# Expert order inverted with one-hot products and tiles gathered by token, in place of a scatter

### What does this kernel compute?

```python
x1 = L1_attn(xn)          # Green's function features, fast weights, feed-forward
x2 = L1_ffn(xn)           # 8 experts, top 2 of each token
x  = x + x1 + x2

# in L1_attn, for each sequence: forward and backward continued fraction, 512 complex steps
a_i = d_i - 1.0 / a_(i-1)

# in L1_ffn, for each token
_, top_k_idx = top_k(logits, 2)
act = gelu(x @ gate0[e]) * (x @ gate1[e])
out = sum over the 2 experts e of weight[e] * (act @ linear[e])
```

### What was edited?

`xs` now holds the normalised tokens in their own order (4096 rows), stored by SyncE in the middle phase, and is no longer zeroed. At the end of the middle phase the order is inverted: for each slot, its token is found. A slot number is split in tile and row; VectorE compares both with a ramp, which gives one-hot tiles, in 8 chunks of 8 token tiles of 128; ScalarE and GpSimd multiply the tile part by the two parts of the token number; TensorE sums in PSUM over all 64. In the expert phase GpSimd gathers the 128 rows of a tile by `token_of` with one indirect DMA for each trip, once the tile before has been transposed. Its additions of `bbk` to `y_all` come between gathers. The continued fraction, and the number of its steps ahead and beside a trip, stay the same.

```diff
-                    for name in ("xe", "xs"):
-                        rows = T[name].shape[0] // B
-                        sp.dma_start(T[name][ds(b * rows, rows), :].rearrange("(p r) d -> p (r d)", p=P),
-                                     zeros[:, 0:rows // P * D]).then_inc(dram_zeroed, 16)
+                    sp.dma_start(T["xe"][ds(b * N, N), :].rearrange("(p r) d -> p (r d)", p=P), zeros[:, 0:N // P * D]).then_inc(dram_zeroed, 16)
...
+        row_no = sb("row_no", [P, P])
+        col_no = sb("col_no", [P, NS])
+        t_no = sb("t_no", [P, NT])
+        p_no = sb("p_no", [P, 1])
+        place_i = sb("place_i", [P, 2, NT], I32)
+        row_of_slot, tile_of_slot = sb("row_of_slot", [P, 2, NT]), sb("tile_of_slot", [P, 2, NT])
+        in_row = y[:, :, :].rearrange("p j d -> p (j d)").bitcast(BF16).rearrange("p (k g n) -> p k g n", k=2, n=P)
+        ids = spare[:, 0:2 * GR * NS].bitcast(BF16).rearrange("p (k g h n) -> p k g h n", k=2, g=GR, h=2)
+        in_tile = spare[:, 2 * GR * NS:4 * GR * NS].rearrange("p (k g n) -> p k g n", k=2, n=NS)
+        idp = sb("idp", [P, NS])
...
+        chunks = [(k, t) for k in range(2) for t in range(0, NT, GR)]
...
+                with sp.Fori(0, B) as b:
+                    sp.wait_ge(y_kept, b + 2)
+                    sp.dma_start(T["xs"][ds(b * N, N), :].rearrange("(j p) d -> p j d", p=P), y_all[:, ds(b * J, J), :]).then_inc(yd_out, 16)
...
+                for n, (k, t) in enumerate(chunks):
+                    pool.wait_ge(eq_ready, n + 1)
+                    if n >= 2:
+                        pool.wait_ge(ids_done, n - 1)
+                    nc.gpsimd.tensor_tensor(ids[:, n % 2, :, 1, :], in_tile[:, n % 2, :, :], last_dim(t_no[:, t:t + GR], NS), ALU.mult).then_inc(high_ready, 1)
...
+                for n in range(len(chunks)):
+                    act.wait_ge(eq_ready, n + 1)
+                    if n >= 2:
+                        act.wait_ge(ids_done, n - 1)
+                    A(ids[:, n % 2, :, 0, :], in_tile[:, n % 2, :, :], ACT.Copy, scale=p_no[:, 0:1]).then_inc(low_ready, 1)
+                    if n == 0:
+                        turned_rows()
...
+                for n in range(len(chunks)):
+                    pe.wait_ge(row_ready, n + 1)
+                    pe.wait_ge(low_ready, n + 1)
+                    pe.wait_ge(high_ready, n + 1)
+                    for i in range(GR):
+                        mm = M(lgp[:, 0:2 * NS], in_row[:, n % 2, i, :], ids[:, n % 2, i, :, :].rearrange("p k n -> p (k n)"),
+                               start=(n + i == 0), stop=(n + i == len(chunks) + GR - 2))
+                    mm.then_inc(ids_done, 1)
...
+                ve.wait_ge(slots_ready, 2)
+                link(V.tensor_scalar(place_i[:, :, :], slot1[:, :, :], P - 1, None, ALU.bitwise_and))
+                link(V.tensor_copy(row_of_slot[:, :, :], place_i[:, :, :]))
+                link(V.tensor_tensor(tile_of_slot[:, :, :], small[:, 6:8, :], row_of_slot[:, :, :], ALU.subtract))
+                link(V.tensor_scalar(tile_of_slot[:, :, :], tile_of_slot[:, :, :], 1.0 / P, None, ALU.mult))
+                ve.wait_ge(y_kept, B + 1)
+                for n, (k, t) in enumerate(chunks):
+                    if n >= 2:
+                        ve.wait_ge(ids_done, n - 1)
+                    V.tensor_tensor(in_tile[:, n % 2, :, :], last_dim(tile_of_slot[:, k, t:t + GR], NS), mid_dim(col_no[:, :], GR), ALU.is_equal).then_inc(eq_ready, 1)
+                    V.tensor_tensor(in_row[:, n % 2, :, :], last_dim(row_of_slot[:, k, t:t + GR], P), mid_dim(row_no[:, :], GR), ALU.is_equal).then_inc(row_ready, 1)
                 link(V.tensor_tensor(tcmp[:, :, :], last_dim(tile_no[0:1, :], E), mid_dim(base[0:1, 2, :], NS), ALU.is_ge))
                 link(V.tensor_reduce(tile_no[0:1, :], tcmp[:, :, :], AX.X, ALU.add))
                 link(V.tensor_scalar(tile_expert[0:1, 0:NS], tile_no[0:1, :], float(E - 1), None, ALU.min))
+                ve.wait_ge(ids_done, len(chunks))
+                link(V.tensor_scalar(idp[:, :], lgp[:, NS:2 * NS], float(P), None, ALU.mult))
+                link(V.tensor_tensor(token_of[:, 0:NS], lgp[:, 0:NS], idp[:, :], ALU.add))
...
-                sp.wait_ge(scattered, 16 * 2 * NT)
-                load(0)
-
-                sp.wait_ge(tx_done, 1)
-                load(1)
-                sp.wait_ge(tx_done, 2)
-                load(2)
-                with sp.Fori(0, NS - 3) as k:
+                with sp.Fori(0, NS) as k:
                     store(k)
-                    sp.wait_ge(tx_done, k + 3)
-                    load(k + 3)
-                for i in range(NS - 3, NS):
-                    store(i)
...
-                for t in range(NT):
-                    for k in range(2):
-                        nc.gpsimd.indirect_dma_start(
-                            out=T["xs"], out_offset=bass.IndirectOffsetOnAxis(ap=slot1[:, k, t:t + 1], axis=0),
-                            in_=y_all[:, t, :], in_offset=None, bounds_check=NS * P - 1, oob_is_err=False,
-                        ).then_inc(scattered, 16)
                 pool.wait_ge(b_in, 16)
-                pool.wait_ge(scattered, 16 * 2 * NT)
-                with pool.Fori(0, B) as b:
-                    own = y_all[:, ds(b * J, J), :]
-                    nc.gpsimd.tensor_tensor(own, own, mid_dim(bbk[:, :], J), ALU.add).then_inc(b_added, 1)
+                for i in range(NS):
+                    if i:
+                        pool.wait_ge(tx_done, i)
+                    nc.gpsimd.indirect_dma_start(
+                        out=xt[:, :], out_offset=None, in_=T["xs"], in_offset=bass.IndirectOffsetOnAxis(ap=token_of[:, i:i + 1], axis=0),
+                        bounds_check=B * N - 1, oob_is_err=False).then_inc(xs_loaded, 16)
+                    if 4 <= i < 4 + B:
+                        own = y_all[:, (i - 4) * J:(i - 3) * J, :]
+                        nc.gpsimd.tensor_tensor(own, own, mid_dim(bbk[:, :], J), ALU.add).then_inc(b_added, 1)
...
-    for name, rows in (("xe", tokens), ("ye", tokens), ("xs", rows2), ("ys", rows2 - P)):
+    for name, rows in (("xe", tokens), ("ye", tokens), ("xs", tokens), ("ys", rows2 - P)):
```

More of the change, by code:

```diff
@@ L129, in build_program @@
         sb("slot1", [P, 2, NT], I32)
+        sb("token_of", [P, T["ys"].shape[0] // P], I32)
         sb("weight1", [P, 2, NT])
-        sb("tile_expert", [1, T["xs"].shape[0] // P], I32)
+        sb("tile_expert", [1, T["ys"].shape[0] // P], I32)
         sb("anti", [P, P])
@@ L303, in _ @@
                 pool.wait_ge(slots_ready, 1)
-                pool.wait_ge(dram_zeroed, 16 * 2 * B)
+                pool.wait_ge(dram_zeroed, 16 * B)
                 for t in range(NT):
@@ L1095, in phase_middle @@
     x_all, y_all, ident, ones, strict, mhalf = (G[n] for n in ("x_all", "y_all", "ident", "ones", "strict", "mhalf"))
-    slot1, weight1, tile_expert = (G[n] for n in ("slot1", "weight1", "tile_expert"))
+    slot1, weight1, tile_expert, token_of = (G[n] for n in ("slot1", "weight1", "tile_expert", "token_of"))
+    GR = 8
     dcol, ccol, gate, lin, decay_mask = (G[n] for n in ("dcol", "ccol", "gate", "lin", "decay_mask"))
@@ L1154, in phase_middle @@
         rows_done, rows_ready, rows_out = sem("rows_done"), sem("rows_ready"), sem("rows_out")
-        v_step, p_step, x1_out = sem("v3_step"), sem("p3_step"), sem("x1_out")
+        v_step, p_step, x1_out, yd_out = sem("v3_step"), sem("p3_step"), sem("x1_out"), sem("yd_out")
+        row_ready, eq_ready, low_ready, high_ready, ids_done = sem("row_ready"), sem("eq_ready"), sem("low3_ready"), sem("high3_ready"), sem("ids_done")
+        chunks = [(k, t) for k in range(2) for t in range(0, NT, GR)]
         NW = C * 4 + 3
@@ L1181, in _ @@
                 sp.wait_ge(rows_out, 48)
+                sp.wait_ge(yd_out, 16 * B)
                 sp.wait_ge(x1_out, 16)
@@ L1195, in _ @@
                                         base=0, pattern=[[1, N]], channel_multiplier=-1).then_inc(c_ready, 1)
-                for tile, pattern, first in ((pref, [[-1, E]], E), (steps128, [[P, NT]], 0), (tile_no, [[1, NS]], 0)):
-                    nc.gpsimd.iota(tile[:, :], pattern=pattern, base=first, channel_multiplier=0,
+                for tile, pattern, first, down in ((pref, [[-1, E]], E, 0), (steps128, [[P, NT]], 0, 0), (tile_no, [[1, NS]], 0, 0),
+                                                   (row_no, [[1, P]], 0, 0), (col_no, [[1, NS]], 0, 0), (t_no, [[1, NT]], 0, 0), (p_no, [[0, 1]], 0, 1)):
+                    nc.gpsimd.iota(tile[:, :], pattern=pattern, base=first, channel_multiplier=down,
                                    allow_small_or_imprecise_dtypes=True).then_inc(c_ready, 1)
@@ L1208, in _, with turned_rows @@
                 A = nc.scalar.activation
+                def turned_rows():
+                    act.wait_ge(rows_done, 1)
+                    A(turned[:, 0, :], cp[0:3 * NT, 0, 0:P], ACT.Copy).then_inc(rows_ready, 1)
```

(20 more changed lines are left out.)

### Where does the old version spend its time?

One profiled execution on the slowest core, in us unless ns is written; L12 is line 12 of the kernel. 1 busy time (PEld: TensorE's weight loads), 2 busy tenths in 40 slices (PEclk: granted clock), 3 DMA queues, 4 the chain that ended last, 5 costly groups with the idle time before them and its releaser, 6 DMA issues. The chain is left out here.

```text
span 2395.5 us, 31585 instructions
## 1 busy us (share of the span) xinstructions
PE 2042.8 (85%) x8828; PEld 1122.7 (47%) x8829; DVE 1296.5 (54%) x4060; ACT 775.1 (32%) x1383; POOL 373.2 (16%) x342
## 2 busy tenths in 40 slices
PE   6775799999999999957008999999589999999997
PEld 3452334444444444426004555555334565556556
DVE  3322465565655646546655666666445455545453
ACT  2210155444454444422002333333212233323322
POOL 1023000000000000323373000000212223222220
PEclk8756899999999999975558999999799999999998
DMA  5534423232231322226221111111200110011010
GB/s 183 193 123 162 111 84 122 64 104 90 84 124 62 110 85 67 76 69 239 84 101 33 44 44 44 44 44 44 88 14 10 36 32 26 27 36 33 21 36 27
DMA packets 113238, 180.60 MB, mean 75 GB/s; under 512 B 22249, under 2 KB 71375, under 8 KB 111992
## 3 DMA queue, kind: packets, MB, share of 16 engines
q1 hardware_dynamic: 94200, 129.12, 16.5%
q0 software_dynamic: 14720, 46.06, 5.9%
q10 hardware_dynamic: 4224, 4.19, 0.6%
HBM read 108.08 MB, written 70.80 MB: 75 GB/s over the span
## 5 line engine op out<-in xcount | busy, mean ns | idle before, releaser
L991 DVE TENSOR_REDUCE nm<-MX 128x2 f32<-128x1024 f32 x256 | 312.7, 1221 | 282.6 <-PE MX L873 281.5
L789 ACT ACTIVATE PT<-EX 128x512 f32<-128x512 f32 x512 | 277.7, 597 | 97.1 <-PE EX L861 94.3
L1596 PE MATMUL gp<-gate,xT 128*128 x568 | 259.3, 600 | 0.6 <-ACT xT L1546 0.6
L2084 DVE TENSOR_TENSOR pm<-S,wd 128x512 f32<-128x512 f32 (+3 forms) x256 | 113.5, 485 | 157.1 <-PE S L1951 156.7
L1639 DVE SCALAR_TENSOR_TENSOR z<-z,nrm,dz (+1 forms) x511 | 111.7, 219 | 84.0 <-DVE nrm L1638 83.8
L1596 PEld LDWEIGHTS gp<-gate,xT 128*128 128x128 f32 x568 | 103.9, 193 | 105.1 <-issue 105.1
L1827 POOL DMA_INDIRECT gt<-scratch_ys,slot x64 | 71.0, 1110 | 517.8 <-POOLq L91 427.1
L886 PE MATMUL AV<-PT,V 128*32 128x512 f32 x1024 | 140.1, 621 | 0.6 <-ACT OT L824 0.6
L861 PE MATMUL EX<-Qs,Ks 50*128 50x512 f32 x512 | 131.2, 509 | 9.1 <-ACT PT L789 4.6
L861 PEld LDWEIGHTS EX<-Qs,Ks 50*128 50x128 f32 x512 | 48.8, 187 | 184.2 <-issue 90.8
L1604 PE MATMUL yp<-lin,hidT 128*128 x568 | 134.5, 380 | 0.8 <-ACT hidT L1563 0.8
(11 more groups left out here) (353 smaller groups left out, 3400.7 us busy)
## 6 DMA issues: line engine op xcount, KB each, us to landing
W<-in_W POOLq DMA_DIRECT2D x16, 1024.0 KB, 7.6
scratch_parts<-parts SPq DMA_DIRECT2D x32, 512.0 KB, 3.9
Qs<-scratch_parts SPq DMA_DIRECT2D x192, 64.0 KB, 2.2
Ks<-scratch_parts SPq DMA_DIRECT2D x192, 64.0 KB, 2.2
scratch_xs<-zeros SPq DMA_DIRECT2D x8, 1152.0 KB, 7.5
xt<-scratch_xs SPq DMA_DIRECT2D x71, 128.0 KB, 2.0
scratch_ys<-ysb SPq DMA_DIRECT2D x71, 128.0 KB, 1.7
gate<-in_gate SPq DMA_DIRECT2D x16, 512.0 KB, 12.3
```

The costliest lines, as they stand in the source:

```text
L789: A(PT[:, t % 2, 2 * p + e, :], EX[:, (4 * t + 2 * p + e) % 3, :], ACT.Exp).then_inc(e_done, 1)
L991: v.tensor_reduce(nm[:, g % 2, :, s], MX[:, :, :], AX.X, ALU.max, negate=True).then_inc(max_taken, 1)
L1596: mm = M(gp[:, g, :], xT[:, c, :], gate[:, c, ds(e, 1), g * HID:(g + 1) * HID].squeeze(1), start=(c == 0), stop=(c == C - 1))
L2084: V.tensor_tensor(pm[:, t % 2, e, 0:n], S[:, (2 * t + e) % 3, 0:n], weights(b, c), ALU.mult).then_inc(p_ready, 1)
```

### How long did it take before?

| | us |
|---|---|
| time, median of 3 runs | 2397.87 (2395.33 to 2400.06) |
| profiled execution, its own time | 2397.2 |
| its span | 2395.5 |
| TensorE (PE) busy | 2042.8 (85%) |
| VectorE (DVE) busy | 1296.5 (54%) |
| ScalarE (ACT) busy | 775.1 (32%) |
| GpSimd (POOL) busy | 373.2 (16%) |

### What did the forecast say?

VectorE's 92 continued-fraction steps ahead of the first product, not the scatters, were taken as the gate of the stage that changes. 2397.9 + 17.5 (inversion) - 10.5 (scatters) = 2404.9 us, predicted as 2405, range 2397 to 2413.

### What happened to the run time?

New time over old: 1.0083, so slower.

| | before | after |
|---|---|---|
| time, median | 2397.87 us (5 runs, 2394.62 to 2406.36) | 2418.94 us (5 runs, 2413.34 to 2425.99) |
| span of the profiled execution | 2395.5 us | 2417.2 us |
| VectorE busy | 1296.5 us | 1334.1 us |
| GpSimd busy | 373.2 us | 399.4 us |

The kernel became slower: the ratio of after to before is 1.0083, with a 95% interval of 1.0054 to 1.0113.

What follows compares the result with a forecast made beforehand.

Steps and rivals of the forecast that it cites:

- the scatters: Start of the expert phase: 64 scatters delay TensorE's first tile, but cost only 11.2 us; 10.5 us counted off.
- TensorE's idle time: Ahead of the first product: TensorE's 102 us of idling mostly stays, because VectorE's 92 steps are the gate.
- the gathers: Expert phase: off the path, each having about 5.9 us of a trip in which TensorE is almost always busy.
- the inversion: Ahead of the expert phase, on the path: 15.5 us for 8 chunks plus about 2 us of short instructions, together 17.5.
- VectorE's two comparisons: In each inversion chunk: 0.73 us for 568 elements and 1.2 us for 1024, so 8 x 1.93 is 15.5 us.
- GpSimd's product: In each inversion chunk: 568 elements, about 1.3 us, keeping pace with VectorE behind two buffers.
- 9 MB of zeros: First phase: zeroing xs is off the path; the strongest case for faster had fewer zeros save some 4 us.

### Why was the prediction right and wrong?

The forecast was slower, 2405 us (2397 to 2413); measured were 2418.94 us, against 2397.87 before. The direction was right, the size was not: the kernel lost 21 us and not 7.

**Right: what bounded the expert phase.** The prediction said that the scatters were not the real gate: VectorE computes 92 steps of the continued fraction ahead of the first product, so without scatters only the 11.2 us that VectorE waited would go, and it counted 10.5. From the end of the middle phase to VectorE's first product (the multiplication that gives a tile's hidden values), 11.8 us went, and VectorE's own wait ahead of that product fell from 11.21 to 0.48 us. TensorE's idle time stayed, as said: its wait for the first tile fell from 102.43 to 11.37 us, and a new one of 66.10 us for VectorE's product took its place.

**Wrong: the sum had no term for the eight additions that GpSimd makes of `bbk` to `y_all`.** The prediction used their 18.46 us only to price another product of GpSimd, and said of the gathers, beside which the additions now run, that they were off the path; for the additions it put nothing. This is the main cause of the measured outcome. While a GpSimd addition runs, a VectorE instruction with two inputs in SBUF waits for its end: an instruction of 0.15 us took 3 us. Before, 8.55 of the 18.46 us (1257.46 to 1266.01) lay in VectorE's wait ahead of its first product; now they lie two at a time in a trip of VectorE that has almost nothing to spare (it waited 0.74 us for TensorE ahead of a product, 0.5 of which its loop takes anyway). Four trips took 11.3 us and not 5.8, with TensorE partly at its lower clock behind them. With the additions left out, the changed kernel took 2390.11 us (28.8 us less), and the kernel before, with them left out too, 2386.9 us (9.7 us less than its median of 2396.58 in those runs). So their move cost 19.1 of the 22.4 us between 2418.94 and 2396.58. What is left without them, 3.2 us, is not clear of the noise.

The Trainium skill, in "SBUF — State Buffer", section "Who interferes with whom", says that VectorE's second input comes through a read interface shared with GpSimd, so that a VectorE instruction with two SBUF inputs contends with a GpSimd instruction that reads SBUF, and it calls the shared port pair an exclusive lock. The traces agree: with the eight additions put into GpSimd's idle time, a VectorE instruction with two inputs in SBUF took 18.67 us beside 18.40 us of them.

**Wrong in size: the inversion.** The prediction added 17.5 us, 15.5 of them for 8 chunks at VectorE's two comparisons, because GpSimd's product "keeps pace behind two buffers". It took 23.5 us. The comparisons themselves were priced well (0.75 and 1.21 us, against 0.73 and 1.2), though 0.73 us for 568 elements gives 1.3 and not 1.2 us for 1024 if it is scaled by length alone. But GpSimd's product did not run beside them: a chunk took 2.74 us and not 1.93, with about 1.0 us in it in which only the product ran (from the end of one comparison to the end of the product, as the rows give them): the comparison of 1024 elements held the product back, and the product the next comparison. With the product moved to ScalarE, the 568-element comparison fell from 1.68 to 0.75 us and the inversion by 5.2 us.

**Missed on the other side: the trips.** The prediction left their length alone. From VectorE's product of tile 10 to that of tile 70, the last, the changed kernel needed 8.8 us less, 5.82 us a trip where it had been 5.97 on average: before, trips of 5.82 and of about 6.1 us alternated. Without the additions on either side, tiles 0 to 70 took 407.9 us with the change and 416.7 without it, so it is not due to them. The likely reason, read from the trace and not tested: before, SyncE issued the load of a tile behind the store of an earlier one, and the store waits for the output; now GpSimd gathers as soon as the tile before is transposed. In the kernel before, TensorE's weight loads waited for `xt` (us in total, times, longest):

```profile
PEld txp L1581 <- DMA xt<-scratch_xs: 12.7, 49, 0.4
```

That wait, 12.7 us in 49 trips, does not occur in the last 60 trips of the changed kernel.

**Right: the rest.** Leaving 9 MB of zeros out brought nothing: in the traces the first scatter starts at 158.20 and 159.93 us with them and at 156.74 to 160.31 us without. The last phase added 1.5 us, the common work ahead of the inversion 1.0; nothing is read from either, as the end of the common work lies anywhere from 1162.60 to 1175.73 us in the six traces.

The measured terms: +1.0 + 23.5 - 11.8 + 16.4 - 8.8 + 1.5 = +21.8 us, against 21.7 us between the spans. The prediction had +17.5 - 10.5 = +7.0. The miss of 14.7 us is thus the stretch of the additions (+16.4) and the undersized inversion (+6.0 more than forecast), less the shorter trips (-8.8), which were not forecast either and hid part of it by luck.

### What carries over to other kernels?

That GpSimd is idle does not make work on it free: for each arithmetic instruction of GpSimd on SBUF, look at what VectorE does in that stretch. If VectorE is the gate there and has instructions with two inputs in SBUF, the whole length of the GpSimd instruction is added to the time (18.4 us for 18.4 us of additions in GpSimd's idle time), and more where TensorE waits too and comes back at its lower clock (28.8 us for 18.9 us of them, two to a trip). When a change removes a wait, list what else lay in it: here the wait had hidden 8.55 us of additions, which the change then had to place somewhere.

### What did the runs show of the hardware that was not expected?

- The exclusion need not end with one instruction of GpSimd. With 8 additions issued back to back, VectorE's waiting instruction did not get in between any two of them and took 18.67 us. In the kernel before, where they come from a loop, VectorE got one instruction in at the end of each addition and then waited again, in rows of 1.91 to 2.27 us. The additions follow each other every 2.3 us in both; what makes the difference is not shown.
- A blocked instruction shows as a long one, not as a wait: the long rows of `sq` and `z` have idle times of at most 0.17 us before them, and GpSimd's product is given as 2.05 us, about 1.0 us of which it ran alone. The sign is a maximum far above the median: over its 511 instructions after the change, `sq` (a 16 x 2 tile) has a median of 149 ns and a maximum of 3058.
- GpSimd's indirect gathers did not have this effect. The one at 1285.98 in the changed kernel, 1.00 us long, ran beside steps of VectorE that kept their 0.75 us.
- VectorE's instructions with one input in SBUF were not held back: `nrm`, a reciprocal, took 0.15 us at 1271.38 in the kernel before, in the middle of the additions, where `sq` ahead of it took 2.27.
